# Terms of the first six tiles added by VectorE, and the loads and sums around them reordered

### What does this kernel compute?

```python
xn = _layernorm(x, axis=-1)                       # x: 2 x 4096 x 4096, float32
attn = jnp.einsum('ds,td->st', w1, w2) * sparse_mask
y = jnp.einsum('bds,st->bdt', xn, attn) + b2
g = jax.nn.gelu(y, approximate=False)
f = jnp.einsum('bsh,oh->bso', xn, W * mask)
return x + g + f
```

### What was edited?

VectorE adds the bias and mean terms of tiles 0 to 5 itself with `scalar_tensor_tensor`, two for Y (`term_y`) and one for F (`term_w`) per tile; before, ScalarE prepared each term and GpSimd added it. GpSimd keeps `add_gelu` for these tiles. Loads of x tiles 6 and 7 are issued after the first and the third mask of W. VectorE's sums of tile 8 stand in front of Y of tile 6, those of 9 in front of F of 6, those of 10 in front of F of 7. Tile 0 is loaded in two halves, each with a semaphore of its own.

```diff
+                if i == 0:
+                    t.wait_ge(x_half, 16)
+                else:
+                    t.wait_ge(x_ld[i % XS], x_count(i))
...
+                    if i == 0 and c == SC // 2:
+                        t.wait_ge(x_ld[0], 16)
...
+            def term_y(i):
+
+                v.wait_ge(y_raw, i + 1)
+                if i == 0:
+                    v.wait_ge(small_ev, 1)
+                    v.wait_ge(c_ld[0], 16)
+                v.scalar_tensor_tensor(ybs(i), csA[:, :], sti(i, NEGM), ybs(i),
+                                       ALU.mult, ALU.add).then_inc(ye_op, 1)
+                v.wait_ge(ye_op, 2 * i + 1)
+                v.scalar_tensor_tensor(ybs(i), b2B[:, :], sti(i, SD), ybs(i),
+                                       ALU.mult, ALU.add).then_inc(ye_op, 1)
+
+            def term_w(i):
+
+                if i == 0:
+                    v.wait_ge(sumw_ev, 1)
+                v.wait_ge(f_ev, i + 1)
+                v.scalar_tensor_tensor(auxs(i), csW[:, :], sti(i, NMR), auxs(i),
+                                       ALU.mult, ALU.add).then_inc(we_op, 1)
...
             group_second(0)
+            for i in range(4):
+                term_y(i)
             statistics(6)
             statistics(7)
             group_first(1)
             group_second(1)
+            term_y(4)
+            term_y(5)
             for i in range(EARLY):
                 f_evacuate(i)
+            for i in range(EARLY):
+                term_w(i)
+            statistics(8)
             y_evacuate(6)
-            statistics(8)
+            statistics(9)
             f_evacuate(6)
             y_evacuate(7)
-            statistics(9)
+            statistics(10)
             f_evacuate(7)
-            statistics(10)
             statistics(11)
             group_first(2)
...
-            for j in range(1, XS):
+            for j in range(1, 6):
                 x_load(j)
             w_load(0)
             w_load(1)
...
                 mask(q)
                 if q + 3 < NQ:
                     w_load(q + 3)
-            for i in range(4):
-                bias(i)
+                if q == 0:
+                    x_load(6)
+                elif q == 2:
+                    x_load(7)
             for j in range(8, 8 + EARLY):
                 x_load(j)
-            for i in range(4):
-                add_w(i)
-                add_gelu(i)
-            bias(4)
-            bias(5)
-            for i in (4, 5):
-                add_w(i)
+            for i in range(EARLY):
                 add_gelu(i)
```

More of the change, by code:

```diff
@@ L59, in build_program @@
         b2B = E(nc.sbuf_tensor("b2B", [128, TS], F32))
-        ta = E(nc.sbuf_tensor("ta", [128, 2 * TS], F32))
         Tq = E(nc.sbuf_tensor("Tq", [128, 1024], F32))
@@ L88, in build_program @@
         sm_ld = [sem(f"sm_ld{i}") for i in range(6)]
+        x_half = sem("x_half")
         x_ld = [sem(f"x_ld{i}") for i in range(XS)]
@@ L109, in build_program @@
         st_set = sem("st_set")
+        ye_op = sem("ye_op")
+        we_op = sem("we_op")
         y_ev = sem("y_ev")
@@ L118, in build_program @@
         sd_set = sem("sd_set")
-        prep_a = sem("prep_a")
         prep_b = sem("prep_b")
@@ L124, in build_program @@
         w_mask = sem("w_mask")
-        u_a = sem("u_a")
         u_op = sem("u_op")
@@ L221, in y_product @@
                     t.wait_ge(sumw_ev, 1)
-                t.wait_ge(x_ld[i % XS], x_count(i))
+                if i == 0:
+                    t.wait_ge(x_half, 16)
+                else:
+                    t.wait_ge(x_ld[i % XS], x_count(i))
                 for c in range(SC):
+                    if i == 0 and c == SC // 2:
+                        t.wait_ge(x_ld[0], 16)
                     if i == 0 and c >= 28:
@@ L345, in x_sums @@
                 v.wait_ge(x_ld[j % XS], x_count(j))
+                if j == 0:
+                    v.wait_ge(x_half, 16)
                 sums(xt(j), S[:, (j % 4) * 128:(j % 4 + 1) * 128], x_sum)
@@ L390, in group_second @@
                 if g >= 3:
-                    v.wait_ge(prep_v, 4 * (g - 2))
-                    v.wait_ge(prep_b, 4 * (g - 2))
+                    if g >= 4:
+                        v.wait_ge(prep_v, 4 * (g - 2) - EARLY)
+                        v.wait_ge(prep_b, 4 * (g - 2) - EARLY)
                     v.wait_ge(gelu_done, 4 * (g - 2))
@@ L413, in y_evacuate @@
                 v.wait_ge(unit_mm, y_unit(i) + 1)
-                v.wait_ge(u_op, i + 1)
+                v.wait_ge(u_op, i - EARLY + 1)
                 v.tensor_tensor(ybs(i), unit_bank(y_unit(i))[:, :], ybs(i),
                                 ALU.add).then_inc(y_ev, 1)
+            def term_y(i):
[14 more added lines that the diff above has]
+                                       ALU.mult, ALU.add).then_inc(we_op, 1)
             def f_evacuate(i):
@@ L479, in square @@
                 if j == 0:
+                    s.wait_ge(x_half, 16)
                     s.wait_ge(a_mm, 32)
@@ L495, in prepare @@
                 s.wait_ge(st_set, i // 4 + 1)
-                if i == 0:
+                s.wait_ge(pre_g, i - 5)
+                if i == EARLY:
                     s.wait_ge(c_ld[0], 16)
[L498 to L507, removed]
+                s.activation(ybs(i), csA[:, :], AF.Identity, scale=sti(i, NEGM))
+                if i >= EARLY + 2:
+                    s.wait_ge(u_op, i - EARLY - 1)
                 s.activation(two(tb, i), b2B[:, :], AF.Identity,
                              scale=sti(i, SD)).then_inc(prep_b, 1)
[L510 to L517, removed]
+                if i >= EARLY + 2:
+                    s.wait_ge(pre_v, i - EARLY - 1)
                 s.activation(two(tv, i), csW[:, :], AF.Identity,
@@ L522, in gelu @@
                 if i < EARLY:
-                    s.wait_ge(u_op, i + 1)
+                    s.wait_ge(ye_op, 2 * (i + 1))
                 else:
@@ L549, in scalar_program @@
             raw(5)
+            root(0)
             square(6)
-            root(0)
-            prepare(0)
-            prepare(1)
+            for i in range(4):
+                gelu(i)
             square(7)
             root(1)
[L556 to L571, removed]
             gelu(4)
             gelu(5)
+            column_sums_w()
             prepare(6)
+            square(8)
+            prepare(7)
+            square(9)
             gelu(6)
-            square(9)
-            prepare(7)
+            square(10)
             gelu(7)
-            square(10)
             square(11)
@@ L626, in x_load @@
                     released(53 + 2 * j)
-                g_.dma_start(out=xt(j), in_=x_in[j, :, :]).then_inc(x_ld[j % XS], 16)
+                if j == 0:
+                    g_.dma_start(out=xt(0)[:, 0:2048], in_=x_in[0, :, 0:2048]).then_inc(x_half, 16)
+                    g_.dma_start(out=xt(0)[:, 2048:D], in_=x_in[0, :, 2048:D]).then_inc(x_ld[0], 16)
+                else:
+                    g_.dma_start(out=xt(j), in_=x_in[j, :, :]).then_inc(x_ld[j % XS], 16)
             def w_load(q):
@@ L648, in bias @@
             def bias(i):
[L649 to L654, removed]
+                g_.wait_ge(prep_b, i - EARLY + 1)
                 g_.tensor_tensor(ybs(i), ybs(i), two(tb, i), ALU.add).then_inc(u_op, 1)
             def add_w(i):
[L658 to L662, removed]
+                g_.wait_ge(xr_ld[i % 6], 16 * (i // 6 + 1))
+                g_.wait_ge(prep_v, i - EARLY + 1)
                 g_.tensor_tensor(auxs(i), auxs(i), two(tv, i), ALU.add).then_inc(pre_v, 1)
@@ L666, in add_gelu @@
                 g_.wait_ge(gelu_done, i + 1)
-                g_.wait_ge(pre_v, i + 1)
+                if i < EARLY:
+                    g_.wait_ge(we_op, i + 1)
+                else:
+                    g_.wait_ge(pre_v, i - EARLY + 1)
                 g_.tensor_tensor(auxs(i), auxs(i), ybs(i), ALU.add).then_inc(pre_g, 1)
```

### What does the profiler show before the change?

The page is one execution under the profiler, slowest core; times in us unless marked ns, Lnnn a source line. Parts: engine busy times, 40 slices in busy tenths (PEclk is TensorE's granted clock), DMA queues, the critical chain, the costliest instruction groups (busy, mean ns, idle before and its releaser), DMA issues.

```text
span 1222.0 us, 14265 instructions; the slowest of 8 cores (1218.6 to 1222.0 us)
## 1 busy us (share of the span) xinstructions
PE 1129.3 (92%) x5067; PEld 569.6 (47%) x5170; DVE 760.7 (62%) x540; ACT 442.7 (36%) x374; POOL 361.7 (30%) x363
## 2 busy tenths in 40 slices
PE   4779999999699909998999999999999999999998
PEld 1324444445355404554555555555555555555554
DVE  0002222129981577888979797877869797887840
ACT  0000000015324425374544536364554536364531
POOL 2101111120586403151432314041422314151422
PEclk9889999999899959998999999999999999999999
DMA  8999999999854963755738374563728374654100
GB/s 133 183 180 199 186 186 189 181 180 169 204 140 64 178 154 69 156 101 106 147 69 173 72 161 79 129 113 94 147 61 172 70 164 77 139 106 101 43 18 27
DMA packets 45430, 156.47 MB, mean 128 GB/s; under 512 B 5296, under 2 KB 5296, under 8 KB 37168
## 3 DMA queue, kind: packets, MB, share of 16 engines
q0 software_dynamic: 22032, 113.29, 54.4%
q1 hardware_dynamic: 23328, 42.26, 10.7%
HBM read 245.74 MB, written 16.78 MB: 215 GB/s over the span
## 4 chain that ended last, share of the span: by engine, by line
PE 65%; DMA 14%; DVE 12%; issue 4%; POOL 3%; ACT 2%; DVEq 0%; POOLq 0%; ACTq 0%; SPq 0%
PE ps L233 27%; PE ps L226 27%; PE ps L280 10%; DVE S L337 9%; DMA w1r<-w_in 8%; DMA out_t<-aux 3%; DMA xi<-x_in 2%; DMA aux<-xres_in 1%; ACT w1r L483 1%; POOL aux L668 1%; PE ps L306 1%; DVE Tq L363 1%; DVE R L365 1%; POOL yb L655 1%; PE ps L265 0%
## 5 line engine op out<-in xcount | busy, mean ns | idle before, releaser
L337 DVE TENSOR_REDUCE S<-w1r 128x128 f32<-128x4096 f32 x80 | 351.2, 4409 | 2.2 <-ACT w1r L483 2.2
L226 PE MATMUL ps<-Ab,w2T 128*128 128x512 bf16 x1005 | 225.1, 379 | 1.2
L233 PE MATMUL ps<-WmT,w2T 128*128 128x512 bf16 x938 | 210.5, 379 | 0.9
L280 PE MATMUL ps<-w2T,w1r 128*128 128x512 bf16 x815 | 182.0, 381 | 8.2 <-DMA w1r<-w_in 6.7
L226 PEld LDWEIGHTS ps<-Ab,w2T 128*128 128x128 bf16 x1024 | 115.9, 113 | 105.1
L323 DVE TENSOR_TENSOR Ab<-ps,aux 128x512 bf16<-128x512 f32 x32 | 20.1, 684 | 224.8 <-PE ps L280 219.5
L655 POOL TENSOR_TENSOR yb<-yb,tb 128x512 f32<-128x512 f32 x64 | 81.2, 1269 | 262.8 <-ACT tb L508 261.6
L233 PEld LDWEIGHTS ps<-WmT,w2T 128*128 128x128 bf16 x960 | 108.2, 113 | 97.9
L668 POOL TENSOR_TENSOR aux<-aux,yb 128x512 f32<-128x512 f32 x64 | 81.4, 1271 | 238.1 <-ACT yb L526 230.3
L483 ACT ACTIVATE w1r<-w2T 128x4096 f32<-128x4096 bf16 x32 | 115.9, 3623 | 75.0 <-DVE S L337 75.0
L337 DVE TENSOR_REDUCE S<-w2T 128x128 f32<-128x4096 bf16 x32 | 141.2, 4411 | 0.0
(11 more groups left out here) (62 smaller groups left out, 945.7 us busy)
## 6 DMA issues: line engine op xcount, KB each, us to landing
w1r<-w_in POOLq DMA_DIRECT2D x64, 512.0 KB, 23.5
w2T<-x_in POOLq DMA_DIRECT2D x32, 1024.0 KB, 10.8
xi<-x_in POOLq DMA_DIRECT2D x16, 1024.0 KB, 12.0
w1r<-x_in POOLq DMA_DIRECT2D x16, 1024.0 KB, 10.6
aux<-xres_in SPq DMA_DIRECT2D x64, 256.0 KB, 4.0
out_t<-aux SPq DMA_DIRECT2D x64, 256.0 KB, 6.8
aux<-sm_in SPq DMA_DIRECT2D x32, 256.0 KB, 15.7
w2T<-w_in POOLq DMA_DIRECT2D x8, 512.0 KB, 33.1
```

The lines of the kernel that those rows point to most:

```text
L226: m = t.matmul(unit_bank(y_unit(i))[:, :], xc(i, c), Ab32[:, c, :], start=(c == 0), stop=(c == SC - 1))
L233: m = t.matmul(unit_bank(f_unit(i))[:, :], xc(i, c), WmT32[:, c, :], start=(c == 0), stop=(c == SC - 1))
L280: i = t.matmul(ps[(b % 2) * 4 + j][:, :], w1s[:, n % 8, dd, j * 128:(j + 1) * 128], w2T32[:, d, :], start=(d == 0), stop=(d == SC - 1))
L337: v.tensor_reduce(dst, src.rearrange("p (h k l) -> p k h l", h=8, l=4), AX.XY, ALU.add).then_inc(read, 1)
```

### How long did it take before?

| | |
|---|---|
| time, median of 3 runs | 1223.29 us (1221.79 to 1225.03) |
| profiled execution, its own time | 1223.58 us, span 1222.0 us |
| PE busy | 1129.3 us (92%) |
| DVE busy | 760.7 us (62%) |
| ACT busy | 442.7 us (36%) |
| POOL busy | 361.7 us (30%) |
| one sum over a tile, L337 DVE, 128x4096 | 4.41 us |
| one masking of W, L645 POOL, 128x2048 | 4.1 us |
| one Y or F of a tile, 32 matmuls | about 6.9 us |

### What was predicted before the run?

TensorE was taken as the limit nearly everywhere, with only its waits to win: 22 us at group 2's fold, 2 us lost before chunk 24, at most a microsecond or two from tile 0; about 20 us, so 1203 us, range 1195 to 1213.

### What happened to the run time?

The kernel needs nearly the same time, 0.47% less.

The kernel after takes 1217.63 us (median of 5 runs, 1215.79 to 1218.83) against 1222.89 us for the kernel before beside it: a ratio of 0.9953, 95% interval 0.994 to 0.9967. It is faster by about 5.3 us, a quarter of what was forecast. PE is busy 1126.9 us (93%), VectorE 783.1 us (64%, before 62%), GpSimd 343.0 us (28%, before 30%).

The account below looks back on a forecast made before the run.

Parts of the forecast that it names:

- 22 us won behind chunk 24: At the fold of group 2: its end comes at 437 instead of 458.7 us, 22 us sooner.
- I count 2 us lost there.: Before chunk 24: eight term operations, 6 us, precede VectorE's sums of tile 7; most of the 9.2 us mask wait goes.
- The rival named as strongest: Before chunk 24: each of eight terms waits out a 4.1 us mask, some 30 us lost, about 1233 us; slower 0.06.
- The order of the sums: Behind F of tile 7: only one tile of sums (8.7 us) and the fold stay, 8.7 us saved.
- The residual of tile 7: GpSimd loses eighteen additions, so x loads, first store and this residual come about 8 to 10 us earlier.
- W sooner: W's first piece comes two tiles of x sooner, removing most of the 9.2 us mask wait; little of it stays.
- Tile 0 in halves: Loading of tile 0: halving it gives at most a microsecond or two.
- Kept to the end: After the fold of group 2: the sum of about 20 us stays, later groups being paced by VectorE, then TensorE.

### Why was the prediction wrong?

Numbers of whole kernels in these parts are medians of core spans, as compared in the section on the result, where no other measure is named.

**Main cause.** The forecast was 1203 us, the time 1217.63. Forecast were 22 us won behind chunk 24 of F of the early tiles (the 32 chunks of W's product for the first six tiles; TensorE meets the small matmul of group 1 behind chunk 24) and 2 us lost in front of it. 19 us were won, and F of the early tiles ended 13.5 us later. So of the 14 us that are missing some 11.5 were lost in front of the end of this F, and 3 are the smaller gain behind it. The loss came about because VectorE got eight term operations in front of the sums of tiles 6 and 7, for which chunk 24 waits, and they took 13.5 us. With these terms moved behind the statistics of group 1, and the gelus that ScalarE makes from them moved along, the kernel took 1200.9 us, against 1213.0 for the change as it was made and 1220.0 before it (1217.3 beside the run with the terms moved). In the profiled execution of the change itself, the one core on which none of the eight waited had a span of 1206.7 us, the six on which two waited 1212.4 to 1215.8 us.

**The step that failed: "I count 2 us lost there."** The sum took the eight terms at 0.75 us, 6 us, and set part of it off against a shorter wait for W's first mask. Two of the eight took 4.55 and 4.37 us, since GpSimd was masking W and both read two SBUF tiles. With one of the two inputs in PSUM all eight took 0.75 us and the group took 6.1 us, so 6.1 of the 13.5 us is work and 7.4 is waiting. The masks that come sooner also fell on the fold of group 0, where a cast went from 0.18 to 4.03 us; the forecast had no term for that. What the earlier masks and GpSimd's lost additions saved VectorE (2.9 and 2.6 us) only paid for the cast and 1.7 us of the terms. TensorE met chunk 24 11.1 us later than before and, after its idle time of 10.43 us, went on at a granted clock of 0.50. From there to the end of F it needed 11.95 us instead of 9.58, so F ended 13.5 us later (385.43 against 371.94).

**The rival named as strongest was the right mechanism, but too large.** It had each of the eight terms wait out a mask and 30 us lost, and it stood only as a risk, at 0.06 for a slower kernel. Two waited; the first six ran while GpSimd itself waited, 4.09 us, for a piece of W. That is luck of timing: on one core GpSimd waited 6.24 us and no term waited at all. With the loads of x back in the old order, so that masks lay over more of the terms, they took 22.5 us, TensorE waited 20.23 us and the kernel took 1220.1 us: the gain was gone. The row for it lay in the trace of before, an operation on 4 elements that took 4.47 us beside a mask; it was put into a rival when it belonged into the sum.

**The gain behind chunk 24 was nearly right.** Forecast were 22 us at the fold of group 2 in two parts. The order of the sums: 8.7 us forecast, and alone in the kernel before it took TensorE's wait for that fold from 33.7 to 25.3 us and the time to 1213.38 us in one execution. The residual of tile 7, for which GpSimd's and then VectorE's step for F of tile 7 wait: 8 to 13 us forecast; counted from the end of F of the early tiles it was there 51.7 us later (437.11 - 385.43) where it had been 62.1 us later (434.00 - 371.94), 10.4 us. By the clock it came 3.1 us later than before, and the loads of x, forecast to go out earlier than 382.76, went out at 386.21: they wait for F, and followed its end by 0.8 us instead of 10.8. No run has this part alone. With the order of the sums alone changed the residual came 61.7 us after the end of F, so that edit does not bring it. From the end of F to the matmul of group 2 the kernel needed 67.9 us instead of 86.9, so 19 us came in. 19 less 13.5 is 5.5 us, and 5.3 us was measured.

**W sooner: the wait was there, but worth nothing.** The forecast let most of the 9.2 us wait for the first mask go. The first mask did run 13.7 us sooner (303.26 against 316.97), yet TensorE still waited 8.18 us, for ScalarE's copy of Y of tile 5 out of PSUM. That copy stood behind a square which waited for VectorE's sum of tile 4, itself 3.1 us later than before because of the cast; in the kernel before it had ended at 319.96, 1.3 us before TensorE went on. The profile named only the later of two releasers. And with the copy put first, on top of the terms moved, the wait went and the kernel took 1199.6 us, against 1200.9 without: TensorE then waited behind chunk 24.

**Tile 0 in halves.** Y of tile 0 started at 265.09 with no wait (267.88 before), and TensorE waited 1.49 us for tile 1 in place of 2.20 for tile 0. VectorE's first sum began 0.7 us sooner (272.15 against 272.89); with the sums as the limit, no more than that can have come of it.

**"Kept to the end" was right.** From the matmul of group 2 to the end it is 762 to 764 us in every kernel (763.1 before, 762.5 after, 762.7 with the terms moved, 763.5 with the sums' order alone).

### What carries over to other kernels?

Before work is given to an engine, find the stage in which it will stand there and ask who waits for what comes behind it: here VectorE idled 32 us in one stage, and in the one before it TensorE already waited 0.4 us for it; terms that the first can hold cost 13.5 us in the second. Price an operation with two SBUF inputs on VectorE by what GpSimd is doing at that time, and put the wait into the sum, not into the risks. When a wait is to be removed, look for what ends just before its releaser, and for the next wait behind it: an idle time in front of an engine that another one paces anyway has no worth.

### What did the runs show of the hardware that was not expected?

A VectorE operation can wait out more than one GpSimd instruction: with the loads of x in the old order a term of 0.75 us took 13.03 us beside three masks that ran back to back for 12.13 us, and went through only when GpSimd had none left. In the kernel after, a term did get through between two such masks (347.65, the second mask ending at 351.57), and the pair took 8.89 us where it took 8.13 beside no term. In these rows the size of the VectorE operation makes no difference: 4 elements per partition took 4.50 us and 512 took 4.55. Nor need the operation start inside the mask: the one on 4 elements began at 334.13, 0.37 us before its mask.

One SBUF input is not always enough to be safe. The terms with one input in SBUF and one in PSUM took 0.75 us inside masks, and the sums (`tensor_reduce`, one input) took 4.41 us whether GpSimd masked or not; but the cast of 32 elements per partition, also with one SBUF input, took 4.03 us beside a mask and 0.18 without.
